# Second rows of odd inner tokens wait for the sum, first rows get two sets of buffers: a mixture-of-experts kernel on one core

## The chip, the core and the metric

The kernel runs on one core of one Trainium2 chip. The engines of the core work in parallel, each through its own list of instructions, and wait for each other through semaphores: TensorE (PE, matmuls and transposes), VectorE (DVE), ScalarE (ACT), GpSimd (POOL, here mostly for gathers and scatters of rows) and SyncE (SP, loads and stores). ScalarE issues stores too. Sixteen DMA engines move the data. The metric is the time of one execution on the device in microseconds; lower is better.

## The reference

The input is 4096 tokens of 256 numbers. A gated attention block comes first; this case does not touch it. Then comes a block of three routed linear layers, with eight experts each, of which every token takes two:

```python
def _moe_linear(x, router_w, expert_w):
    logits = x @ router_w.T
    vals, idx = jax.lax.top_k(logits, K)          # K = 2
    probs = jax.nn.softmax(vals, axis=-1)
    onehot = jax.nn.one_hot(idx, n_exp, dtype=x.dtype)
    combine = jnp.einsum('tk,tke->te', probs, onehot)
    for e in range(n_exp):
        out = out + combine[:, e:e + 1] * (x @ expert_w[e].T)
...
g = _moe_linear(xt, router_gate, w_gate)          # 256 -> 1024
u = _moe_linear(xt, router_up, w_up)              # 256 -> 1024
inter = jax.nn.silu(g) * u
d = _moe_linear(inter, router_down, w_down)       # 1024 -> 256
```

## The kernel before

**Tiles.** The tokens are cut into T = 32 tiles of 128; below, "token t" means such a tile. For each matrix the rows of all tokens are sorted by expert into NT = 71 tiles of 128 rows, so that a tile meets one expert. The products of the gate and up matrix go to DRAM in sorted order (`sorted_d[GATE]`, `sorted_d[UP]`). The place of a token's two rows in them is in `pos`: "first rows" are those of its first expert (column 0), "second rows" those of its second (column 1). Each is a gather of 128 x 1024 numbers, 512 KB, by an indirect DMA that GpSimd issues.

**An inner token.** For a token t the inner value is made from four such gathers: gate first and second rows, up first and second rows.
- ScalarE scales the first rows (L956 gate, L957 up; for even tokens only L954 up).
- VectorE adds the scaled second rows (L1804 gate, L1807 up). L1807 counts up the semaphore `c_u`.
- ScalarE takes the SiLU of the gate sum (L959), and VectorE multiplies both (L1817), which counts up `c_done`.
- The product is stored to `inter_d`. TensorE turns it (L1262), ScalarE copies it (L978), TensorE makes the logits of the third router (L1269), and VectorE picks two experts (from L1828 on).

Even tokens ("early") have their gate half done ahead of time, in `h_of`, a part of the area of `x_sb`, and need only the two gathers of the up matrix here; they have two sets of buffers and are gathered four tokens ahead. Odd tokens need all four gathers, have one set of four buffers (`in4[1][0]` to `in4[1][3]`) and are gathered two tokens ahead.

**The order of the work.** The order on each engine is written out by hand, one step for each tile. In the third matrix (`DOWN`), step s of TensorE turns the rows of tile s + 1 (L1225), makes the first half of the product of tile s (L1251), turns token t = s + 14 in the middle of it (L1262), makes the second half and then the logits. This holds for s = 2 to 17, so tokens 16 to 31; the tiles up to number 24 can only hold rows of tokens 0 to 15 and so can run beside them. In the same step ScalarE does L978 of token t, then the scaling and SiLU of token t + 1, and then copies a finished product (L930). VectorE copies turned rows (L1879), makes the sums and the product of token t + 1, and picks the experts of token t. GpSimd, in step s, requests the rows of a later inner token (L735), waiting for `c_done` of the token whose buffers they go into, then the rows of tile s + 4 (L698), and scatters tile s - 1 to `y_d` (L741). A request that waits holds up all requests behind it on GpSimd.

**Names that the change touches.** `gather_products` (L722) issues an inner token's gathers, `inner` (L950) is ScalarE's part, `inner_part` (L1798) VectorE's. `c_got` counts landed gathers, 16 for each.

Of the kernel before, what the change touches and what calls it, by code (L numbers as in the profile page):

```python
# [28 lines left out]
P = 128  # L29
# [95 lines left out]

def next_in_set(t):
    return t + 4 if early(t) else t + 2


ROUTED_FROM = {GATE_B: 6, UP_A: 18, UP_B: 30, DOWN_A: max(INNER_A) + 1}  # L130
# [66 lines left out]
def block_kernel(nc, x_in, ln_g, ln_b, w_h, bh_value, bh_gate, w_qk, b_qk, os_gamma, os_beta, rel_emb, w_out,  # L197
                 b_out, r_gate, w_gate, r_up, w_up, r_down, w_down, bucket_in, out):
    with ExitStack() as ctx:
# [156 lines left out]
        class OneHots:  # L356


            def __init__(self, area):
# [11 lines left out]
        h_of = [x_flat[:, n * INNER:(n + 1) * INNER] for n in range(HELD_H)]  # L371
        second_y = [ring[:, b * INNER:(b + 1) * INNER] for b in range(2)]
        up_of = [in4[0][2:4], in4[0][0:2], in4[1][2:4]]
        out_in = [in8[:, c * 2 * INNER:(c + 1) * 2 * INNER].rearrange("p (t k d) -> p t k d", k=2, d=D)
                  for c in range(CHUNKS)]

# [46 lines left out]
        x1_stored, x1_back = sig("x1_stored"), sig("x1_back")  # L423
        c_y0, c_z0, c_g, c_h, c_done = sig("c_y0"), sig("c_z0"), sig("c_g"), sig("c_h"), sig("c_done")
        c_u = sig("c_u")
        c_t_mm, c_t_ready, c_log_mm, c_lg = sig("c_t_mm"), sig("c_t_ready"), sig("c_log_mm"), sig("c_lg")
        c_stored = [sig(f"c_stored{b}") for b in range(2)]

# [190 lines left out]
        def _(pool):  # L619
# [99 lines left out]
                    pool.indirect_dma_start(into, None, sorted_d[GATE][0:known, :],  # L719
                                            indexed(pos["gate"][:, t, k:k + 1])).then_inc(h_got[n % 2].sem, 16)  # L720

            def gather_products(t, ks=range(4)):  # L722

                if early(t):
                    ks = range(2, 4)
                    if t >= 4:
                        pool.wait_ge(c_done.sem, t - 4 + 1)
                elif t >= 2 and ks[0] == 0:
                    pool.wait_ge(c_done.sem, t - 2 + 1)
                known = (FIRST if t < HT else NT) * P  # L730
                for k in ks:
                    r = (GATE, UP)[k // 2]
                    at = pos[r.matrix][:, t, k % 2:k % 2 + 1]
                    into = up_of[inner_set(t)][k - 2] if k >= 2 else in4[1][k]
                    pool.indirect_dma_start(into, None, sorted_d[r][0:known, :],  # L735
                                            indexed(at)).then_inc(c_got[inner_set(t)].sem, 16)

            def scatter_rows(s):
                g = DOWN.base + s
# [45 lines left out]
            pool.wait_ge(h_g.sem, 2 * HELD_H)  # L785
            for s in range(2):
                gather_rows(DOWN.base + s)
            gather_products(HT + 1, range(2))
            for s in range(2, AHEAD_DOWN):
                gather_rows(DOWN.base + s)  # L790
            products_stored(DOWN.base - 1)
            gather_products(HT)
            gather_rows(DOWN.base + AHEAD_DOWN)
            gather_products(HT + 1, range(2, 4))
            gather_products(HT + 2)
            for s in range(1, NT):
                if s in INNER_DOWN and next_in_set(INNER_DOWN[s]) < T:
                    gather_products(next_in_set(INNER_DOWN[s]))
                if s + AHEAD_DOWN == SURE:
                    pool.wait_ge(routed.sem, DOWN_B.n + 1)  # L800
                    inter_stored(T)
                if s + AHEAD_DOWN < NT:
                    gather_rows(DOWN.base + s + AHEAD_DOWN)
                if s >= 1:
                    scatter_rows(s - 1)
# [3 lines left out]
        def _(act):  # L809
# [138 lines left out]
                    .then_inc(y_stored[g % Y_SLOTS].sem, 16)  # L948

            def inner(t):  # L950
                act.wait_ge(c_got[inner_set(t)].sem, got_inner(t))
                gate_0, up_0 = in4[1][0], up_of[inner_set(t)][0]
                if early(t):
                    act.activation(up_0, up_0, ACT.Copy, scale=comb["up"][:, 0, t:t + 1]).then_inc(c_z0.sem, 1)  # L954
                    return
                act.activation(gate_0, gate_0, ACT.Copy, scale=comb["gate"][:, 0, t:t + 1]).then_inc(c_y0.sem, 1)  # L956
                act.activation(up_0, up_0, ACT.Copy, scale=comb["up"][:, 0, t:t + 1]).then_inc(c_z0.sem, 1)  # L957
                act.wait_ge(c_g.sem, t // 2 + 1)
                act.activation(gate_0, gate_0, ACT.Silu).then_inc(c_h.sem, 1)  # L959
# [373 lines left out]
        def _(dve):  # L1333
# [463 lines left out]

            def inner_part(t):  # L1798
                b = t % 2
                gate_0 = h_of[t // 2 % HELD_H] if early(t) else in4[1][0]  # L1800
                up_0, up_1 = up_of[inner_set(t)]
                if not early(t):
                    dve.wait_ge(c_y0.sem, t // 2 + 1)
                    dve.scalar_tensor_tensor(out=gate_0, in0=in4[1][1], scalar=comb["gate"][:, 1, t:t + 1], in1=gate_0,  # L1804
                                             op0=ALU.mult, op1=ALU.add).then_inc(c_g.sem, 1)
                dve.wait_ge(c_z0.sem, t + 1)
                dve.scalar_tensor_tensor(out=up_0, in0=up_1, scalar=comb["up"][:, 1, t:t + 1],  # L1807
                                         in1=up_0, op0=ALU.mult, op1=ALU.add).then_inc(c_u.sem, 1)
                dve.wait_ge(c_u.sem, t + 1)
                if early(t):  # L1810
                    dve.wait_ge(h_made.sem, t // 2 + 1)
                else:
                    dve.wait_ge(c_h.sem, t // 2 + 1)
                if t >= 2:
                    dve.wait_ge(c_t_mm.sem, t - 2 + 1)
                    dve.wait_ge(c_stored[b].sem, 16 * (t // 2))
                dve.tensor_tensor(inter[b], gate_0, up_0, ALU.mult).then_inc(c_done.sem, 1)  # L1817
# [151 lines left out]
```

## Time and profile before

| | before |
|---|---|
| median of 3 runs | 1345.13 us |
| lowest, highest | 1338.93, 1345.42 us |
| profiled execution | 1342.18 us |
| its span | 1340.4 us |
| mean granted TensorE clock | 0.979 of full speed |
| PE busy | 1248.6 us, 93% |
| VectorE, ScalarE, GpSimd busy | 596.2, 462.9, 443.6 us |
| moved by DMA | 331.66 MB, 247 GB/s |

The times come from three runs of the same program; the profile is one more execution, 1342.18 us long, whose first and last instruction are 1340.4 us apart. All places in the trace are counted in microseconds from the first instruction. The stage that the change touches is the third matrix beside the inner tokens 16 to 31, about 945 to 1080 us. In a row of the timeline, what stands in brackets is the time that the engine was idle before it and what released it.

### The profile page before, as it was taken

Reading aid. Unit: us, or ns where it says so; the run is one execution under the profiler, and the core shown is the slowest. Engines: PE = TensorE matmul, PEld = TensorE weight load, DVE = VectorE, ACT = ScalarE, POOL = GpSimd, SP = SyncE. Lnnn points to the kernel's source line nnn. Section 1 sums busy time; section 2 is a strip of 40 time slices with the busy share of each in tenths; the row PEclk is TensorE's granted clock in tenths of the full one; section 3 lists DMA queues with packets and bytes.
Section 4 is the critical chain, followed back from the end, with each engine's and each line's share of the span. In section 5 each row is a group of like instructions: output and inputs, shape, how many; then the busy total and the mean of one; then the engine's idle time right before and its main releaser. Section 6 shows DMA issues by size and latency. Waiting matters only on the chain.

```text
span 1340.4 us, 18683 instructions
## 1 busy us (share of the span) xinstructions
PE 1248.6 (93%) x5412; PEld 813.1 (61%) x5412; DVE 596.2 (44%) x1549; ACT 462.9 (35%) x819; POOL 443.6 (33%) x451
## 2 busy tenths in 40 slices
PE   4999999997999999999999997999888899999992
PEld 2445547886544444444455554544777798888882
DVE  6455333559445662222244453572455572112323
ACT  2343331331312222434244453443344432222322
POOL 3000010111321223443435435341665525444430
PEclk9999999999999999999999998999999999999996
DMA  6222264451894459796799999897898865575545
GB/s 202 115 94 94 94 265 166 161 209 33 321 357 170 173 184 315 278 364 237 282 408 407 413 360 394 316 338 272 340 332 332 307 267 178 156 279 168 179 140 200
DMA packets 95602, 331.66 MB, mean 247 GB/s; under 512 B 13824, under 2 KB 27008, under 8 KB 86048
## 3 DMA queue, kind: packets, MB, share of 16 engines
q0 software_dynamic: 38880, 132.28, 28.6%
q1 hardware_dynamic: 25664, 101.41, 20.2%
q10 hardware_dynamic: 30976, 96.90, 18.2%
q8 instruction: 49, 0.80, 0.2%
q14 instruction: 33, 0.27, 0.1%
HBM read 200.65 MB, written 129.89 MB: 247 GB/s over the span
## 4 chain that ended last, share of the span: by engine, by line
PE 71%; DMA 15%; DVE 6%; ACT 3%; POOL 2%; issue 2%; ACTq 0%; DVEq 0%; POOLq 0%; SPq 0%
PE bank L1251 41%; DMA arena<-sorted,pos_up 7%; DMA sorted<-arena 6%; PE bank L1225 5%; PE bank L1071 4%; PE bank L1065 4%; PE bank L1137 3%; PE bank L1126 2%; PE bank L1123 2%; PE bank L1093 2%; POOL arena L735 2%; PE bank L1269 2%; PE bank L1262 1%; DVE arena L1817 1%; PE bank L1059 1%
## 5 line engine op out<-in xcount | busy, mean ns | idle before, releaser
L1251 PE MATMUL bank<-arena 128*128 x2272 | 782.6, 490 | 8.0 <-ACT arena L915 6.8
L1251 PEld LDWEIGHTS bank<-arena 128*128 128x128 f32 x2272 | 417.0, 192 | 234.4 <-issue 208.5
L1795 DVE COPY arena<-bank 128x512 f32<-128x512 f32 x142 | 98.1, 691 | 284.6 <-PE bank L1251 184.8
L704 POOL DMA_INDIRECT arena<-x_d,ids x142 | 137.9, 971 | 220.9 <-PE bank L1225 151.6
L936 ACT ACTIVATE arena<-bank 128x512 f32<-128x512 f32 x142 | 84.7, 597 | 332.9 <-PE bank L1251 238.6
L1225 PEld LDWEIGHTS bank<-ident,arena 128*128 128x128 f32 x852 | 105.1, 145 | 64.1 <-issue 56.6
L1225 PE MATMUL bank<-ident,arena 128*128 128x128 f32 x852 | 130.2, 275 | 6.8 <-DMA arena<-x_d,ids 5.2
L915 ACT ACTIVATE arena<-bank 128x256 f32<-128x256 f32 (+1 forms) x213 | 96.5, 453 | 67.7 <-PE bank L1225 66.3
L1879 DVE COPY arena<-bank 128x512 f32<-128x512 f32 x65 | 44.9, 691 | 147.3 <-PE bank L1225 146.6
L741 POOL DMA_INDIRECT y_d<-arena,slots x71 | 72.4, 1019 | 114.0 <-ACT arena L930 107.3
L698 POOL DMA_INDIRECT arena<-inter_d,ids x71 | 69.3, 976 | 60.1 <-issue 19.8
L735 POOL DMA_INDIRECT arena<-sorted,pos_up x64 | 63.5, 992 | 56.9 <-DVE arena L1817 19.9
L930 ACT ACTIVATE arena<-bank 128x256 f32<-128x256 f32 x71 | 27.2, 382 | 145.7 <-PE bank L1251 145.7
L1269 PEld LDWEIGHTS bank<-rd_sb,arena 128*128 128x128 f32 x512 | 62.2, 192 | 9.5 <-ACT arena L978 5.5
L1262 PE MATMUL bank<-ident,arena 128*128 128x128 f32 x256 | 36.7, 290 | 28.8 <-DVE lg L1828 14.5
L1269 PE MATMUL bank<-rd_sb,arena 128*128 128x8 f32 x512 | 59.2, 251 | 0.3 <-ACT arena L978 0.3
L1137 PE MATMUL bank<-arena 128*128 128x256 f32 x256 | 57.4, 382 | 1.6 <-DVE arena L1479 1.6
L1071 PE MATMUL bank<-arena 128*128 128x512 f32 x128 | 56.5, 593 | 1.3 <-DVE arena L1436 1.3
L674 POOL TENSOR_SCALAR arena<-arena,gamma_col,beta_col 128x512 f32<-128x512 f32 x8 | 10.2, 1279 | 143.1 <-ACT arena L843 143.1
L1065 PE MATMUL bank<-arena 128*128 128x512 f32 x128 | 57.6, 603 | 0.0
L1262 PEld LDWEIGHTS bank<-ident,arena 128*128 128x128 f32 x256 | 30.6, 148 | 44.0 <-DVE arena L1817 40.0
L682 POOL TENSOR_TENSOR arena<-arena 128x1024 f32<-128x1024 f32 x8 | 18.9, 2372 | 113.6 <-ACT arena L870 113.6
(231 smaller groups left out, 1234.1 us busy)
## 6 DMA issues: line engine op xcount, KB each, us to landing
sorted<-arena ACTq DMA_DIRECT2D x142, 512.0 KB, 5.8
arena<-in_w_gate SPq DMA_DIRECT2D x16, 1024.0 KB, 8.4
arena<-in_w_up SPq DMA_DIRECT2D x16, 1024.0 KB, 8.3
inter_d<-arena ACTq DMA_DIRECT2D x32, 512.0 KB, 6.9
gate_d<-arena SPq DMA_DIRECT2D x8, 1024.0 KB, 3.9
v_d<-arena SPq DMA_DIRECT2D x8, 1024.0 KB, 3.9
arena<-gate_d SPq DMA_DIRECT2D x8, 1024.0 KB, 4.9
arena<-v_d SPq DMA_DIRECT2D x8, 1024.0 KB, 6.9
```

Source lines behind the costliest of these rows:

```text
L704: pool.indirect_dma_start(rows_in[b], None, x2_d[0:known, :], indexed(ids[r][:, s:s + 1]))\
L735: pool.indirect_dma_start(into, None, sorted_d[r][0:known, :], indexed(at)).then_inc(c_got[inner_set(t)].sem, 16)
L915: ins = act.activation(rows_t[g % 2][:, 0:w], bank[2 * (g % 2)][:, 0:w], ACT.Copy)
L936: ins = act.activation(y[:, 0:512], bank[4 + 2 * (g % 2)][:, :], ACT.Copy)
L1065: ins = pe.matmul(bank[3 + c % 2][:, :], wh_sb[:, k, HID + c * P:HID + (c + 1) * P], nt_s[b][:, k, :], start=(k == 0), stop=(k == KD - 1))
L1071: ins = pe.matmul(bank[5 + s % 2][:, :], nt_s[b][:, k, s * P:(s + 1) * P], wh_sb[:, k, 0:HID], start=(k == 0), stop=(k == KD - 1))
L1137: ins = pe.matmul(bank[4 + h][:, (s % 2) * D:(s % 2 + 1) * D], gated[c][:, s * P:(s + 1) * P], wo_sb[:, c, :], start=(c == 0), stop=(c == ...
L1225: ins = pe.transpose(bank[2 * (g % 2) + k // 4][:, (k % 4) * P:(k % 4 + 1) * P], rows[:, k * P:(k + 1) * P], ident[:, :])
L1251: ins = pe.matmul(bank[4 + 2 * (g % 2) + h][:, 0:w], rows_t[g % 2][:, k * P:(k + 1) * P], w_sb_all[:, ds(slab * SLAB + (k * width + h * w) ...
L1262: ins = pe.transpose(bank[first + 2 * (k // 4)][:, (k % 4) * P:(k % 4 + 1) * P], inter[t % 2][:, k * P:(k + 1) * P], ident[:, :])
L1269: ins = pe.matmul(bank[first][:, 0:E], inter_t[:, k * P:(k + 1) * P], rd_sb[:, k, :], start=(k == 0), stop=(k == KI - 1))
L1795: dve.tensor_copy(y_s[g % Y_SLOTS][:, 512:1024], bank[5 + 2 * (g % 2)][:, :])\
```

## The change

Three things change, for the odd tokens of the second half only (17, 19, ... 31; `late_odd`). Their first rows get two sets of buffers, used in turn: the old ones, and one made of `h_of[0]` (free once token 16 is done) and `y_s[2]` (free once the last up product is stored). They are gathered four tokens ahead, when the product of the token before in the same set is done. The second rows keep their one set; they are gathered two tokens ahead as before, but wait for `c_u` (the sums are made, the second rows are read) and not for `c_done` (the product is made). And the first and second rows have semaphores of their own.

```diff
+def late_odd(t):
+    return t >= HT and not early(t)
+def odd_turn(t):
+    return (t - HT) // 2
...
+        first_of = [(in4[1][0], in4[1][2]), (h_of[0], y_s[2])]
+        def first_rows(t):
+            if early(t):
+                return h_of[t // 2 % HELD_H], up_of[inner_set(t)][0]
+            return first_of[odd_turn(t) % 2 if late_odd(t) else 0]
...
-            def gather_products(t, ks=range(4)):
+            def gather_products(t):
+                ks = range(4)
...
+            def gather_first(t, k):
+                n = odd_turn(t)
+                if n == 0:
+                    pool.wait_ge(c_done.sem, HT)
+                if n == 1:
+                    pool.wait_ge(c_done.sem, HT + 1)
+                if n >= 2:
+                    pool.wait_ge(c_done.sem, t - 4 + 1)
+                r = (GATE, UP)[k]
+                pool.indirect_dma_start(first_rows(t)[k], None, sorted_d[r][0:NT * P, :],
+                                        indexed(pos[r.matrix][:, t, 0:1])).then_inc(odd_first[n % 2].sem, 16)
+            def gather_second(t, k):
+                if t >= HT + 2:
+                    pool.wait_ge(c_u.sem, t - 2 + 1)
+                r = (GATE, UP)[k]
+                pool.indirect_dma_start(in4[1][2 * k + 1], None, sorted_d[r][0:NT * P, :],
+                                        indexed(pos[r.matrix][:, t, 1:2])).then_inc(odd_second.sem, 16)
...
-            gather_products(HT + 1, range(2))
+            gather_first(HT + 1, 0)
+            gather_second(HT + 1, 0)
...
-            gather_products(HT + 1, range(2, 4))
+            gather_first(HT + 1, 1)
+            gather_second(HT + 1, 1)
             gather_products(HT + 2)
             for s in range(1, NT):
-                if s in INNER_DOWN and next_in_set(INNER_DOWN[s]) < T:
-                    gather_products(next_in_set(INNER_DOWN[s]))
+                if s in INNER_DOWN:
+                    t = INNER_DOWN[s]
+                    if early(t) and t + 4 < T:
+                        gather_products(t + 4)
+                    if not early(t) and t + 2 < T:
+                        for k in range(2):
+                            gather_second(t + 2, k)
+                    first = HT + 3 if t == HT else t + 4
+                    if late_odd(first) and first < T:
+                        for k in range(2):
+                            gather_first(first, k)
...
             def inner(t):
-                act.wait_ge(c_got[inner_set(t)].sem, got_inner(t))
-                gate_0, up_0 = in4[1][0], up_of[inner_set(t)][0]
+                if late_odd(t):
+                    n = odd_turn(t)
+                    act.wait_ge(odd_first[n % 2].sem, 32 * (n // 2 + 1))
+                    act.wait_ge(odd_second.sem, 32 * (n + 1))
+                else:
+                    act.wait_ge(c_got[inner_set(t)].sem, got_inner(t))
+                gate_0, up_0 = first_rows(t)
```

The first place where GpSimd's order changes is around token 16. Before, on GpSimd, from the scatter of tile 0 on (`sorted0` is the gate matrix's, `sorted1` the up matrix's, `y_d` the scatters, `inter_d` the rows of the third matrix; in brackets the semaphores waited for):

```order
L741 DMA y_d<-arena,slots 17281x256 [waits y_ready]
L735 DMA arena<-sorted1,pos_up 128x1024 [waits c_done]
L735 DMA arena<-sorted1,pos_up 128x1024
L698 DMA arena<-inter_d,ids2 128x1024 [waits turned_mm]
L741 DMA y_d<-arena,slots 17281x256 [waits y_ready]
L735 DMA arena<-sorted0,pos_gate 128x1024 [waits c_done]
L735 DMA arena<-sorted0,pos_gate 128x1024
L735 DMA arena<-sorted1,pos_up 128x1024 x2
L698 DMA arena<-inter_d,ids2 128x1024 [waits turned_mm]
L741 DMA y_d<-arena,slots 17281x256 [waits y_ready]
```

The same place after the change, on GpSimd (L768 is a gather of first rows, L776 one of second rows, `x_sb` holds `h_of[0]`):

```order
L782 DMA y_d<-arena,slots 17281x256 [waits y_ready]
L755 DMA arena<-sorted1,pos_up 128x1024 [waits c_done]
L755 DMA arena<-sorted1,pos_up 128x1024
L768 DMA x_sb<-sorted0,pos_gate 128x1024 [waits c_done]
L768 DMA arena<-sorted1,pos_up 128x1024 [waits c_done]
L717 DMA arena<-inter_d,ids2 128x1024 [waits turned_mm]
L782 DMA y_d<-arena,slots 17281x256 [waits y_ready]
L776 DMA arena<-sorted0,pos_gate 128x1024 [waits c_u]
L776 DMA arena<-sorted1,pos_up 128x1024 [waits c_u]
L768 DMA arena<-sorted0,pos_gate 128x1024 [waits c_done]
L768 DMA arena<-sorted1,pos_up 128x1024 [waits c_done]
L717 DMA arena<-inter_d,ids2 128x1024 [waits turned_mm]
```

The first rows of token 19 moved in front of one gather of rows and one scatter; of the four gathers that waited for token 17's product, two now wait for its sums, and the two behind them are already those of token 21.

In ScalarE's part, before, an odd token's scaling waits for one semaphore:

```order
L978 ACTIVATE arena<-bank7 128x512
L956 ACTIVATE arena<-arena,comb_gate 128x1024 [waits c_got2]
L957 ACTIVATE arena<-arena,comb_up 128x1024
L959 ACTIVATE arena<-arena 128x1024 [waits c_g]
L930 ACTIVATE arena<-bank4 128x256 [waits y_scattered0,y_mm]
```

After, on ScalarE, for a token of the second set (its gate rows lie in `x_sb`):

```order
L1035 ACTIVATE arena<-bank7 128x512
L1013 ACTIVATE x_sb<-x_sb,comb_gate 128x1024 [waits odd_second,odd_first1]
L1014 ACTIVATE arena<-arena,comb_up 128x1024
L1016 ACTIVATE x_sb<-x_sb 128x1024 [waits c_g]
L982 ACTIVATE arena<-bank4 128x256 [waits y_scattered0,y_mm]
```

Nothing moved on ScalarE; the one wait became two, and the buffers alternate.

## Rows read from the trace of the kernel before

**Rows 1.** Section 1 of the page: busy time, share of the span, instructions.
```profile
PE 1248.6 (93%) x5412; PEld 813.1 (61%) x5412; DVE 596.2 (44%) x1549; ACT 462.9 (35%) x819; POOL 443.6 (33%) x451
```
**Rows 2.** Chain of waits, 1011 to 1028 us: start, length, what.
```profile
1011.62 1.24 DVE arena L1817
1013.12 0.96 POOL arena L735
...
1016.87 8.13 DMA arena<-sorted,pos_up
1025.02 1.16 ACT arena L956
1026.20 1.30 DVE arena L1804
```
**Rows 3.** Busy time by stretch, from one odd token's L1262 to the next.
```profile
core 0: us, PE busy (x) PEld busy (x) DVE busy (x) ACT busy (x) POOL busy (x), PEclk, DMA share, GB/s
962.25:980.33 18.08, 14.04 (x97) 12.85 (x96) 8.70 (x17) 8.08 (x12) 8.96 (x10) 1.00 0.95 387
980.33:996.17 15.84, 15.76 (x96) 14.08 (x97) 9.20 (x19) 8.08 (x12) 11.24 (x10) 0.89 0.91 320
996.17:1013.07 16.90, 14.08 (x96) 12.88 (x97) 9.11 (x19) 8.08 (x12) 10.18 (x10) 1.00 0.96 354
1013.07:1030.17 17.10, 14.08 (x97) 12.88 (x97) 9.11 (x20) 8.08 (x12) 10.16 (x10) 1.00 0.87 324
1030.17:1046.68 16.51, 14.08 (x97) 12.88 (x97) 9.11 (x20) 8.08 (x12) 10.18 (x10) 1.00 0.91 334
1046.68:1062.96 16.28, 14.07 (x96) 12.87 (x97) 9.10 (x19) 8.08 (x12) 8.29 (x8) 1.00 0.77 276
1062.96:1078.79 15.83, 15.74 (x97) 14.31 (x97) 9.12 (x20) 8.08 (x12) 9.93 (x10) 0.89 0.87 315
```
**Rows 4.** Waits, 962.25 to 1078.79 us, of PE and POOL: in all, times, longest.
```profile
PE bank L1262 <- DVE lg L1828: 14.5, 5, 4.0
...
POOL arena L735 <- DVE arena L1817: 27.8, 7, 6.4
```
**Rows 5.** Timeline of PE, transposes of tokens 20, 21 and 22.
```profile
988.98 1.04 PE L1262 MATMUL bank<-ident,arena 128*128 128x128 f32 x8
...
996.17 1.06 PE L1262 MATMUL bank<-ident,arena 128*128 128x128 f32 x8
...
1003.14 1.04 PE L1262 MATMUL bank<-ident,arena 128*128 128x128 f32 x8
```
**Rows 6.** Timeline of DVE, token 25.
```profile
1027.41 1.28 DVE L1807 SCALAR_TENSOR_TENSOR arena<-arena,comb_up 128x1024 f32<-128x1024 f32 x1
1028.72 1.22 DVE L1817 TENSOR_TENSOR arena<-arena 128x1024 f32<-128x1024 f32 x1
```
**Rows 7.** Timeline of POOL, 957 to 966 us and one row at 992 us.
```profile
957.23 0.94 POOL L698 DMA_INDIRECT arena<-inter_d,ids  x1 [0.30 <-issue]
958.47 1.33 POOL L741 DMA_INDIRECT y_d<-arena,slots  x1 [0.30 <-issue]
961.64 0.96 POOL L735 DMA_INDIRECT arena<-sorted,pos_gate  x1 [1.85 <-DVE arena L1817]
...
965.38 0.93 POOL L735 DMA_INDIRECT arena<-sorted,pos_up  x1 [0.30 <-issue]
...
992.51 1.85 POOL L741 DMA_INDIRECT y_d<-arena,slots  x1 [0.31 <-issue]
```
**Rows 8.** All gathers from the sorted products, 940 to 1080 us.
```profile
DMA to landing us min/median/max: 5.0/6.2/10.7
```
**Rows 9.** Busy time by stretch, two stretches of full DMA engines, columns as Rows 3.
```profile
962.00:975.00 13.00, 13.00 (x93) 12.18 (x93) 5.06 (x13) 4.08 (x7) 9.21 (x10) 1.00 1.03 418
...
1034.00:1042.00 8.00, 8.00 (x59) 7.54 (x59) 3.35 (x9) 2.15 (x4) 6.31 (x6) 1.00 1.00 378
```
**Rows 10.** Timeline of ACT, the first scaling of token 19.
```profile
975.18 1.15 ACT L956 ACTIVATE arena<-arena,comb_gate 128x1024 f32<-128x1024 f32 x1 [3.84 <-DMA arena<-sorted,pos_up]
```

More of the change, by code:

```diff
@@ L425, in block_kernel @@
         c_u = sig("c_u")
+        odd_first, odd_second = [sig(f"odd_first{b}") for b in range(2)], sig("odd_second")
         c_t_mm, c_t_ready, c_log_mm, c_lg = sig("c_t_mm"), sig("c_t_ready"), sig("c_log_mm"), sig("c_lg")
@@ L727, in gather_products @@
                         pool.wait_ge(c_done.sem, t - 4 + 1)
-                elif t >= 2 and ks[0] == 0:
+                elif t >= 2:
                     pool.wait_ge(c_done.sem, t - 2 + 1)
@@ L1799, in inner_part @@
                 b = t % 2
-                gate_0 = h_of[t // 2 % HELD_H] if early(t) else in4[1][0]
-                up_0, up_1 = up_of[inner_set(t)]
+                gate_0, up_0 = first_rows(t)
+                up_1 = up_of[inner_set(t)][1]
                 if not early(t):
```

## The prediction, made before the changed kernel ran

> **What bounds the kernel now.** I read the busy shares first: TensorE is busy for 93% of the span [rows 1], so only the few places where it stands still can give time back. In the order of time, the chain of waits comes next. Between 958 and 1062 us it leaves TensorE and repeats one loop, once for each odd inner token of the second half: VectorE's product, GpSimd's gathers, a DMA, ScalarE's scaling, VectorE again [rows 2]. So this loop, not TensorE, sets the pace there. One turn covers two token tiles and two tiles of the third matrix.
>
> I then cut the stretch at the starts of L1262 for the odd tokens (17, 19, ... 31), which gives seven intervals: 18.08, 15.84, 16.90, 17.10, 16.51, 16.28 and 15.83 us, 116.5 in all [rows 3]. In that stretch TensorE waits 14.5 us in five pieces, each put down to VectorE's copy of logits, which stands right behind the late product on VectorE; GpSimd waits 27.8 us in seven pieces for that same product [rows 4].
>
> What an interval costs when no rows are late is also in the trace. From the transposes of token 20 to those of token 21 it is 996.17 - 988.98 = 7.19 us, and from there to those of token 22 it is 1003.14 - 996.17 = 6.97 us [rows 5]: 14.16 us for a pair. The 7.19 holds ScalarE's and VectorE's own chain for an odd token (L978, L956, L1804, L959, L1817), which the change leaves as it is. A check: the second interval is 15.84 us with TensorE at a mean clock of 0.89, its busy time 15.76 us against 14.08 us in the intervals at full clock [rows 3]. That is 1.68 us of slow clock, and 15.84 - 1.68 = 14.16.
>
> **What the old loop is made of.** The product begins at 1011.62; GpSimd's first of four gathers begins at 1013.12, the last at 1016.87, and its data is down 8.13 us later; L956 then starts at 1025.02 [rows 2]. From product to product it is 17.1 us (the next one starts at 1028.72, [rows 6]).
>
> **The change, part by part.**
> - Second rows wait for c_u (L1807) and not for c_done (L1817). L1807 begins 1.31 us ahead of L1817 [rows 6], so the gathers may start 1.3 us sooner.
> - Two gathers stand between the sum and the next use, not four. A step on GpSimd takes 1.25 us (961.64 to 965.38 is three of them) [rows 7], so the last one starts 2.5 us sooner in its turn.
> - The first rows (1 MB of the 2 MB) are requested behind the second rows and four tokens ahead. They wait for c_done of the token just summed, which comes 1.3 us after c_u, while the two second gathers occupy GpSimd for 2.5 us; that wait costs nothing.
> - Added semaphore waits on ScalarE: two in place of one. No row shows the price of a wait that is already met; it lies between nothing and 0.3 us, the pause in front of a GpSimd step that waits for nothing [rows 7], so up to 1.5 us over five intervals. I take nothing, since L956 is not seen to pause where its rows are early: the 7.19 us of [rows 5] hold such a case. The count of gathers, scatters and bytes is the same.
>
> The new loop from sum to sum: 0.3 us to the first gather, 1.25 to the second, its landing time L, then L956, L1804 and L1807 (1.16 + 1.30 + 1.28). Together 5.3 + L. It stays under 14.16 us as long as L is under 8.8 us. Gathers of these tensors landed in 5.0 to 10.7 us, median 6.2 [rows 8]. With 6.2 the loop is 11.5 us and off the path. What is late next is TensorE's own work with the odd token's chain, at 14.16 us.
>
> GpSimd per pair: six gathers of halves, two of rows, two scatters, ten steps of 1.25 us are 12.5 us, plus one longer step (up to 1.85 us in place of 0.95 to 1.0, [rows 7]); about 13.4 us, under 14.16 but close. I put 0.1 us per interval on this.
>
> The DMA engines: six half gathers, two row gathers and two stores of 512 KB and two scatters of 128 KB are 5.5 MB a pair; the fifth interval moved 334 GB/s x 16.51 us = 5.51 MB [rows 3]. At 14.16 us that asks for 389 GB/s. Full stretches moved 418 GB/s (962 to 975) and 378 GB/s (1034 to 1042) [rows 9]. At 378 a pair takes 14.6 us; the excess of 0.4 us a pair piles up in the queue, and the 2.6 us between L = 6.2 and 8.8 hold five pairs of it. The last two intervals also carry fewer bytes, as the gathers run out.
>
> **The first interval does not gain.** The queue is already full there: 418 GB/s at a share of 1.03 from 962 to 975 [rows 9]. In the order of GpSimd's instructions the first rows of token 19 go ahead of one gather of rows and one scatter, and the last gather of its second rows then starts at 963.9 instead of 965.4: where GpSimd ended that scatter, at 959.8, two more steps (2.5 us), a pause of 0.3 and one gather of 1.25 now come before it [rows 7]. But the bytes ahead of the last one are the same as before, so it lands when it did, and L956 of token 19 starts at 975.2 as before [rows 10]. Bounds: no loss and no gain by the full queue, up to 2.5 us of loss if the queue empties before GpSimd's later requests, up to 18.08 - 14.16 = 3.9 us of gain if requests made earlier do land earlier. I take zero, since the row shows a full queue. TensorE's stop before 980 then stays and its slow clock after it too, so the second interval stays at 15.84 us, where nothing waited for rows.
>
> **The sum.** Intervals three to seven were 16.90 + 17.10 + 16.51 + 16.28 + 15.83 = 82.62 us. After: 5 x 14.16 = 70.80, plus 5 x 0.1 for GpSimd, 71.3. Gain 11.3 us. It contains the slow clock of the seventh interval (15.74 against 14.08 us busy, [rows 3]), which follows a stop of TensorE that goes. What comes behind token 31 (the last table, the rest of the third matrix's tiles, the output) is TensorE's or one serial chain and moves forward whole; I book no change. The profiled execution took 1342.18 us: 1330.9. The median of the three runs is 1345.13 us, 3 us above it, in a spread of 1338.93 to 1345.42; taken off the median it is 1333.8 us, which is my forecast.
>
> **A rule on the bandwidth.** The trace's full stretches moved 378 and 418 GB/s [rows 9]. The Trainium skill (DMA: Bandwidth & Descriptors, Specifications) gives an HBM limit of about 358 GB/s for each core. By it, an estimate, a pair could not take less than 5.5 MB / 358 = 15.4 us and the gain would be 5.6 us; the 418 GB/s of 962 to 975 speaks against it on one core running alone.
>
> **A rule on the landing time.** The rows say 5.0 us at the least, 6.2 in the middle [rows 8]. The Trainium skill (the same page, Anatomy of one DMA) fits a DMA of GpSimd as 2.0 us plus its bytes at 436 GB/s, 3.2 us for 512 KB. By the page the loop would be 8.5 us and by the row 11.5; both are under 14.16 and the sum is the same, but by the page no backlog of this size could bring the loop back, while by the row's longest time it does (below).
>
> **The rivals.**
> - *The DMA engines are the bound.* Share and rate of the third and fifth interval (0.96 at 354, 0.91 at 334 GB/s) make 367 to 369 GB/s at a share of one [rows 3]: 5.51 / 0.367 = 15.0 us a pair, five are 75.1, gain 7.5 us, 1337.6. For it: shares of 0.87 to 0.96 before anything is speeded up. Against it: 418 GB/s where the queue was deep, and the slack that absorbs it. The limit that the Trainium skill gives, above, would end near it.
> - *The queue is long and the wait returns.* With first rows, even rows and row gathers ahead of them the second rows land after the longest time seen, 10.7 us: 5.3 + 10.7 = 16.0 us, five are 80.2, gain 2.4 us, 1342.7. For it: the last gather of token 19 took 9.8 us. Against it: that was in the fullest queue of the stretch [rows 9].
> - *The first interval gains too* (its 3.9 us and the 1.68 us of slow clock after it): 16.9 us in all, 1328.2. For it: requests 1.5 us earlier; against it: the full queue.
> - *Slower: GpSimd becomes the bound by back-pressure.* With more in the queue a gather or scatter may hold GpSimd for 1.85 us and 0.3 us, 2.15 in place of 1.25 [rows 7]. Its ten steps decide from a mean of 1.65 us on (16.5 us a pair, the mean of the old intervals); at eight of ten long ones a pair is 19.7 us, five are 98.5, and the kernel 15.9 us slower, 1361. For it: the step of 1.85 us exists. Against it: in the fullest queue, from 961.64 to 965.38, the steps start 1.24 to 1.26 us apart.
>
> **How the numbers follow.** Forecast 0.53, DMA bound 0.17, long queue 0.13, first interval too 0.10, back-pressure 0.07. Half a per cent is 6.7 us, about what a measurement here tells from no change. Forecast, the first interval and three quarters of the DMA case are faster by more: 0.75. The rest of that case, and most of the long queue's, is within: 0.19. Slower 0.06. The range goes from 1327 (the larger gain, and a median of the after runs that falls as the runs before spread) to 1341 (a gain of 4 us, between the two queue cases).
>
> **What would show it.** Right: intervals three to seven between L1262 of odd tokens at 14.1 to 14.4 us, no wait of TensorE over 0.3 us in them, mean clock 1.00; ScalarE's L956 line of odd tokens following L978 at once; GpSimd's wait in front of the second gathers near 1 us; the first interval near 18 us and the second near 15.8. The forecast is wrong if DMA shares sit at 1.0 with intervals of 15 us, if the gather steps grow over 1.4 us, or if the first rows of token 19 push its second rows past 975.2.

## The result, and the profile after

The changed kernel took 1328.85 us (median of four runs, 1325.94 to 1333.78) against 1343.16 us for the kernel before (four runs, 1338.93 to 1345.42). The ratio is 0.9894, 95% interval 0.9862 to 0.9926: about 1.1% faster. The same kernel, run twice more beside the kernel before, gave 0.9908 (0.9886 to 0.9930) and 0.9901 (0.9861 to 0.9940).

| | before | after |
|---|---|---|
| median | 1343.16 us | 1328.85 us |
| profiled execution | 1342.18 us | 1333.78 us |
| its span | 1340.4 us | 1332.0 us |
| from token 17's L1262 to token 31's | 116.5 us | 105.3 us |

The profiled execution of after is the slowest of its four runs, so its trace holds 8.4 us of the 14.3 us between the medians. L1262 of before is L1319 now, L956 is L1013, L1807 is L1864 and L1817 is L1874; L735 has become L755 (even tokens and the start), L768 (first rows) and L776 (second rows).

The view that answers to [rows 3], busy time by stretch from one odd token's L1319 to the next, after the change:

```profile
core 0: us, PE busy (x) PEld busy (x) DVE busy (x) ACT busy (x) POOL busy (x), PEclk, DMA share, GB/s
963.00:981.65 18.65, 14.05 (x97) 12.85 (x96) 8.60 (x16) 8.08 (x12) 11.15 (x11) 1.00 1.03 416
981.65:997.50 15.85, 15.76 (x97) 14.27 (x97) 9.05 (x20) 8.08 (x12) 10.88 (x11) 0.89 0.99 366
997.50:1011.66 14.16, 14.07 (x97) 12.88 (x97) 9.04 (x20) 7.97 (x12) 11.11 (x11) 1.00 0.96 345
1011.66:1025.82 14.16, 14.07 (x96) 12.88 (x97) 9.04 (x19) 7.97 (x12) 11.11 (x11) 1.00 1.01 373
1025.82:1039.98 14.16, 14.08 (x96) 12.88 (x97) 9.04 (x19) 7.97 (x12) 11.11 (x11) 1.00 1.02 403
1039.98:1054.14 14.16, 14.07 (x96) 12.88 (x97) 9.04 (x19) 7.97 (x12) 9.55 (x9) 1.00 0.98 360
1054.14:1068.30 14.16, 14.08 (x97) 12.88 (x97) 9.04 (x20) 7.97 (x12) 8.03 (x8) 1.00 0.83 290
```

Five intervals are 14.16 us to the hundredth, with TensorE busy for 14.07 of it. The first two are 18.65 and 15.85 us, against 18.08 and 15.84 in [rows 3]: the second stands, the first is 0.57 us longer. The waits of TensorE in that stretch, which answer to [rows 4]: in all, times, longest.

```profile
PE bank L1319 <- DVE lg L1885: 4.6, 1, 4.6
```

Of five pieces one is left, the one in front of token 19. GpSimd's order in the middle, the timeline of POOL from token 23's second rows on:

```profile
1011.39 0.96 POOL L776 DMA_INDIRECT arena<-sorted,pos_gate  x1 [0.31 <-issue]
1012.66 0.94 POOL L776 DMA_INDIRECT arena<-sorted,pos_up  x1 [0.30 <-issue]
1013.90 0.94 POOL L768 DMA_INDIRECT x_sb<-sorted,pos_gate  x1 [0.30 <-issue]
1015.14 1.87 POOL L768 DMA_INDIRECT arena<-sorted,pos_up  x1 [0.30 <-issue]
...
1022.38 1.57 POOL L717 DMA_INDIRECT arena<-inter_d,ids  x1 [0.30 <-issue]
...
1025.56 0.96 POOL L776 DMA_INDIRECT arena<-sorted,pos_gate  x1 [0.30 <-issue]
```

From the first L776 of one token to that of the next it is 14.17 us and every pause is 0.3 us: GpSimd waits for no semaphore here, with two long steps of ten (what they wait for is shown in the last section). The 27.8 us that it waited in [rows 4] are gone but for 9.2 us at three places. Its second-row gathers land early; all L776 between 975 and 1056 us:

```profile
DMA to landing us min/median/max: 5.9/6.5/7.6
```

Token 19's second rows do not; all L776 between 956 and 966 us:

```profile
DMA to landing us min/median/max: 10.0/10.9/11.9
```

The last of them began at 964.53 us and landed 11.9 us later, which is longer than any time in [rows 8].

The sum of the trace: the stage gives 11.2 us (116.54 - 105.30). It starts 0.75 us later than before (963.00 against 962.25), and what follows token 31 is 2.1 us longer (1332.0 - 1068.3 = 263.7 against 261.6). Most of the 2.1 is TensorE's clock behind the stop for the last table, where the columns are as above. Before:

```profile
1117.50:1127.50 10.00, 9.92 (x57) 8.89 (x58) 1.38 (x2) 1.96 (x4) 6.83 (x7) 1.00 0.86 256
```

And after, the same place:

```profile
1107.30:1117.30 10.00, 9.91 (x45) 8.36 (x46) 1.38 (x2) 1.58 (x3) 6.83 (x7) 0.83 0.78 249
```

A mean clock of 0.83 over 10 us is 1.7 us of work lost. 11.2 - 0.75 - 2.1 is the 8.4 us between the two profiled executions.

### The profile page after: what moved, and what is told of

It is laid out like the page before. It is cut to its first block, busy times and chain, and to the rows that moved or that the text cites. A ratio compares the mean times of both kernels' runs of the same rounds, so it can differ in the third digit from the quotient of the medians.

```text
span 1332.0 us, 18691 instructions
## 1 busy us (share of the span) xinstructions
PE 1249.2 (94%) x5412; PEld 812.8 (61%) x5412; DVE 595.3 (45%) x1549; ACT 462.0 (35%) x819; POOL 449.7 (34%) x451
## 4 chain that ended last, share of the span: by engine, by line
PE 78%; DMA 12%; DVE 4%; POOL 2%; issue 2%; ACT 1%; ACTq 0%; DVEq 0%; POOLq 0%; SPq 0%
PE bank L1308 46%; DMA sorted<-arena 8%; PE bank L1282 6%; PE bank L1128 4%; PE bank L1122 4%; PE bank L1194 3%; PE bank L1326 3%; PE bank L1183 2%; DMA arena<-sorted,pos_up 2%; PE bank L1180 2%; PE bank L1150 2%; PE bank L1319 2%; PE bank L1116 1%; PE bank L1103 1%; PE bank L1211 1%
## 5 line engine op out<-in xcount | busy, mean ns | idle before, releaser
L1282 PEld LDWEIGHTS bank<-ident,arena 128*128 128x128 f32 x852 | 105.1, 145 | 64.5 <-issue 56.5
L782 POOL DMA_INDIRECT y_d<-arena,slots x71 | 71.8, 1011 | 116.7 <-ACT arena L982 110.3
L755 POOL DMA_INDIRECT arena<-sorted,pos_up x48 | 45.2, 942 | 52.9 <-DVE arena L1874 20.8
L1864 DVE SCALAR_TENSOR_TENSOR arena<-arena,comb_up 128x1024 f32<-128x1024 f32 x32 | 41.0, 1282 | 30.0 <-ACT arena L1011 30.0
L1319 PE MATMUL bank<-ident,arena 128*128 128x128 f32 x256 | 36.2, 288 | 17.8 <-DVE arena L1874 12.5
```

The costliest lines, as they stand in the source:

```text
L782: pool.indirect_dma_start(y_d[:, :], indexed(slots[:, s:s + 1]), y_down[s % OUT_SLOTS], None)\
L1282: ins = pe.transpose(bank[2 * (g % 2) + k // 4][:, (k % 4) * P:(k % 4 + 1) * P], rows[:, k * P:(k + 1) * P], ident[:, :])
```

## The experiments

**Once more the changed kernel.** No edit.

> The changed kernel once more, in more rounds beside the kernel before, since its gain (14.3 us by medians, 8.4 us between the two profiled executions) is larger in one measure than in the other. Theory: the stage of the odd tokens gives 11.2 us (five intervals of 14.16 us for 16.5 on average, 0.6 us lost in the first), the rest is spread between executions: intervals 14.16 us again, ratio 0.990 to 0.993. Rival: something outside the stage got faster too, ratio 0.989 or lower, with a stage elsewhere in the trace that is shorter by 2 us or more.

Measured: 1330.92 us (six runs) against 1345.02 (23 runs), ratio 0.9908 (0.9886 to 0.9930). Seven intervals: 18.42, 15.85, then 14.16 five times (one 14.17), 105.1 us. The stage accounts for 11.5 of the 14.1 us between the medians. The stage began at 958.1 us here (token 17) and at 963.0 in the first trace: several microseconds arise before it, from one execution to the next. There is one trace of the kernel before, so every gain of the stage in this text is against its 116.54 us.

**Only the sums.** First rows keep one set and are requested two tokens ahead, behind the second rows.

```diff
-            return first_of[odd_turn(t) % 2 if late_odd(t) else 0]
+            return first_of[0]
...
-                if n >= 2:
-                    pool.wait_ge(c_done.sem, t - 4 + 1)
+                if n >= 1:
+                    pool.wait_ge(c_done.sem, t - 2 + 1)
...
-                    first = HT + 3 if t == HT else t + 4
-                    if late_odd(first) and first < T:
-                        for k in range(2):
-                            gather_first(first, k)
+                        for k in range(2):
+                            gather_first(t + 2, k)
```

> Only the second rows follow the sums; first rows have one set, requested two tokens ahead behind the second rows. Theory (loop of waits): 0.3 us, four steps to the last gather (3.75), its landing 8 us, 3.74 us of ScalarE and VectorE: 15.8 us an interval, 1.1 us less than before, gain of 4 to 6 us on the kernel before. Rival (the two buffer sets are not needed, the earlier start is what counts): 14.2 us intervals and the whole gain of 11 to 14 us.

Measured: 1341.82 us (ten runs), ratio 0.9979 (0.9959 to 0.9998), about 3 us. Intervals 16.50, 15.79, 15.79, 16.44, 15.67, 16.34 and 15.30, 111.8 us in all. In the chain of waits of this kernel the DMA of the last gather is back:

```profile
1014.97 7.87 DMA arena<-sorted,pos_up
...
1022.87 1.16 ACT arena L1009
```

The loop of waits gives its interval about as expected (intervals three to seven average 15.9 us, 15.8 were expected, 16.5 is the kernel before), and the rival is out. The gain of 3 us is under the 4 to 6 that I expected: the earlier start alone is worth about 0.6 us an interval, not 1.1.

**Only the sets.** Two sets of first rows, the second rows wait for the product.

```diff
-                    pool.wait_ge(c_u.sem, t - 2 + 1)
+                    pool.wait_ge(c_done.sem, t - 2 + 1)
```

> Two sets of first rows, but the second rows wait for the last product as before. Theory: the loop is 1.31 us longer than in the changed kernel: 6.6 us plus a landing time of 6.5 us is 13.1 us, up to 7.6 us makes 14.2: still hidden, intervals 14.16 to 14.4 us, the whole gain. Rival (following the sums carries part of the gain): intervals of 15.0 to 15.5 us, half of the gain or less.

Measured: 1329.30 us (four runs), ratio 0.9897 (0.9871 to 0.9923). Intervals 18.36, 15.83, then 14.16 to 14.17 five times, 105.0 us. The whole gain without the sums. With the sets in place the wait for the sums buys nothing: the loop is 6.6 us plus a landing time, and here that was, for all L776 between 975 and 1056 us,

```profile
DMA to landing us min/median/max: 5.5/6.2/6.5
```

so at most 13.1 us.

**The sets, but in the wrong order.** Same buffers, same bytes, same steps; GpSimd requests the first rows in front of the second rows.

```diff
-                    if not early(t) and t + 2 < T:
-                        for k in range(2):
-                            gather_second(t + 2, k)
                     first = HT + 3 if t == HT else t + 4
                     if late_odd(first) and first < T:
                         for k in range(2):
                             gather_first(first, k)
+                    if not early(t) and t + 2 < T:
+                        for k in range(2):
+                            gather_second(t + 2, k)
```

> Two sets of first rows and the early wait in name, but GpSimd requests the first rows (four ahead) in front of the second rows (two ahead). Same bytes, same steps, same buffers. Theory: the last second-row gather starts where the fourth gather started before, so intervals are 16.3 to 17.1 us and the gain is 0 to 1 us. Rival (what counts is that half of the bytes is taken out of the turn ahead of time, or the DMA rate): intervals near 14.2 to 15 us.

Measured: 1344.61 us (ten runs), ratio 0.9994 (0.9976 to 1.0013): no gain. Intervals 20.29, 16.83, 17.08, 16.95, 16.91, 17.04, 17.07. The chain of waits of this kernel, one turn:

```profile
1013.99 1.24 DVE arena L1874
...
1015.48 0.96 POOL x_sb L768
...
1016.75 0.94 POOL arena L768
...
1018.00 0.94 POOL arena L776
...
1019.24 7.92 DMA arena<-sorted,pos_up
...
1027.24 1.16 ACT arena L1013
```

The product releases two gathers of first rows, which nobody needs for four tokens, and the second rows' last gather starts at 1019.24, the fourth in its turn, as in [rows 2]. So neither the second set by itself nor asking for half of the bytes ahead of time gives the time; it is the place in GpSimd's order. In this trace the stage is even 5.6 us longer than in the kernel before (122.2 against 116.5 us), mostly in the first interval, which lay outside what I expected.

**An extra step on GpSimd.** For each odd token a small gather (128 KB) into a spare tile that nobody reads.

```diff
+                    if not early(t):
+                        if t > HT + 1:
+                            pool.wait_ge(extra_got[0].sem, 16 * odd_turn(t))
+                        pool.indirect_dma_start(extra_rows[0][:, :], None, x2_d[0:TOK, :],
+                                                indexed(ids[UP][:, 0:1])).then_inc(extra_got[0].sem, 16)
```

> The changed kernel, with one more small gather (128 KB into a spare tile that nobody reads) for each odd token behind its first-row requests, eight in all. In the changed kernel GpSimd has no idle time left in the intervals in the middle: ten steps take 14.16 us with two of them long (1.9 and 1.6 us). Theory (the long steps are GpSimd held by a full queue; the time belongs to the DMA engines): the extra step of 1.25 us takes time from the long ones, intervals grow by the bytes alone, to 14.2 to 14.7 us. Rival (GpSimd is the bound by its own steps): intervals grow by a whole step, to 15.3 to 15.5 us, and the kernel loses 5 to 7 us on the changed one.

Measured: 1332.95 us (six runs), ratio 0.9934 (0.9911 to 0.9958). Intervals 19.94, 16.76, 14.17, 15.75, 14.88, 14.30, 14.16. The third to the fifth, where all steps are there, average 14.9, between the two expectations. By ratio the kernel is 3.5 to 5.4 us slower than the changed one in its first two comparisons; the first two intervals lost time too. The fourth, busy time of this kernel, columns as above:

```profile
1010.23:1025.98 15.75, 14.07 (x96) 12.88 (x97) 9.04 (x20) 8.08 (x12) 12.40 (x12) 1.00 0.96 351
```

There GpSimd's steps follow each other without a wait for 15.75 us (from the gather at 1011.20 to that at 1026.95), two of them still long (1.87 and 1.91 us). The long ones did not shrink to make room there, and the DMA engines moved less (351 GB/s) than in the fourth interval of the changed kernel (373). So in that interval GpSimd is the bound. In the fifth only one step is long (1.86 us; the other took 1.04). Counted on GpSimd itself, from the first L778 of one token to that of the next (L776 in the changed kernel), the three turns from 994.85 us on take 16.35, 15.75 and 14.90 us, against 15.11, 14.17 and 14.16 from 996.28 us on in the changed kernel: 1.2 us more on average, about the whole step. One extra step of 1.25 us is more than the changed kernel has room for; TensorE lost only a part of it, since GpSimd was not behind at first.

**The bytes in front of token 19.** Three kernels on the first two intervals, edits on the changed kernel. In the first, token 20's gathers go behind token 19's second rows:

```diff
-                    if early(t) and t + 4 < T:
+                    if early(t) and t + 4 < T and t != HT:
                         gather_products(t + 4)
                     if not early(t) and t + 2 < T:
                         for k in range(2):
                             gather_second(t + 2, k)
+                    if t == HT + 1:
+                        gather_products(HT + 4)
```

> The changed kernel, with token 20's two gathers (1 MB) requested behind token 19's second rows instead of in front. Theory (the first interval is bound by the bytes that stand in the queue ahead of token 19's last gather): 1.05 MB less at 415 GB/s, 2.5 us: first interval 15.9 to 16.4 us in place of 18.5, TensorE's stop before token 19 2 us or less, the second interval 14.2 to 15.9 us, 2 to 4 us faster than the changed kernel. Rival (it is bound by a latency after GpSimd's request): the last gather starts at most 2.5 us sooner, but not before the sums of token 17; first interval over 17.5 us.

In the second, SyncE holds back the last expert's down weights:

```diff
             sp.wait_ge(c_got[inner_set(HT)].sem, got_inner(HT))
+            sp.wait_ge(c_done.sem, HT + 4)
             load_expert(E - 1, w_down)
```

> The changed kernel, with the load of the last expert's down weights (1 MB) held back until token 19 is done. Theory (bytes in the queue): up to 2.5 us less in the first interval, less if the load had drained by then; 16.0 to 17.5 us. Rival (the weights' own queue takes nothing from the gathers): 18.4 us as before.

And both edits together:

> Both edits together. Theory (bytes in the queue): first interval 14.2 to 15 us, no slow clock in the second (14.2 us): 4 to 6 us faster than the changed kernel, 16 to 19 us faster than the kernel before. Rival (latency): as the changed kernel, within 1 us in these two intervals.

Measured:

| kernel | ratio (interval) | first, second, third interval | all seven |
|---|---|---|---|
| token 20 behind | 0.9894 (0.9864 to 0.9924) | 14.50, 17.24, 14.16 us | 102.5 us |
| weights at token 19 | 0.9874 (0.9849 to 0.9899) | 14.13, 18.07, 15.84 us | 104.7 us |
| both | 0.9915 (0.9896 to 0.9934) | 14.13, 18.02, 15.84 us | 104.6 us |

Each edit takes 4 us or more out of the first interval, more than I expected, and each gives part or most of it back in the second or third: now token 21's rows are late. I had expected the second to stay or fall, and by its ratio the kernel with both edits is not faster than the changed one, which was not run beside these three. Where the 4 us come from is seen in the landing of token 19's second rows; in the kernel with the weights at token 19, all L777 (its line for those gathers) between 956 and 966 us:

```profile
DMA to landing us min/median/max: 7.0/7.2/7.3
```

The last one landed after 7.3 us in place of 11.9, with the same 8.7 us between tokens 16 and 17 and the request as long behind token 17's transposes (1.4 and 1.5 us). That is 4.6 us for 1.05 MB, which at 416 GB/s are only 2.5 us. So the load does delay the gathers, but its bytes at the full rate explain about half; the rest stays open. Busy time of "both", second interval, columns as above:

```profile
971.16:989.18 18.02, 14.08 (x96) 12.88 (x97) 9.04 (x19) 8.08 (x12) 12.36 (x12) 1.00 1.02 399
```

The DMA engines are full there, now with the weights that were held back to just this place (their load was issued at 971.02 us). With token 20's gathers behind and the weights where they were, it is GpSimd too: it waits for no semaphore from 962 to 990 us, starts token 21's last gather at 979.17 and sees it land 9.8 us later.

**The weights out of the way.** The same hold, but until token 28 is done; with and without the move of token 20's gathers.

```diff
+            sp.wait_ge(c_done.sem, HT + 13)
```

> The changed kernel, with token 20's gathers behind token 19's second rows, and the load of the last expert's down weights (1 MB) held back until token 28 is done, where the queue has room. Before this run, moving the even gathers alone left 14.5 and 17.2 us in the first two intervals, moving the weights to token 19 alone 14.1, 18.1 and 15.8, both together 14.1, 18.0 and 15.8. Theory (a backlog of about 2 MB of bytes from before the stage is worked off at the DMA engines' rate, and either edit only puts the wait off to the next odd token): with 1 MB really out of the way the second interval falls by 2.5 us, to 14.2 to 15 us, seven intervals in 99.1 to 101 us against 105.1 in the changed kernel. Rival (a latency of GpSimd's own requests, long steps included, sets the second interval): it stays at 17 to 18 us, the seven intervals at 102 us or more.

> Only the weights held back until token 28 is done; token 20's gathers in front as in the changed kernel. Theory (bytes): the first interval falls as it did when the weights were held back to token 19 (14.1 us), and the second now has no weights in front of token 21's rows: 14.2 to 15.5 us in place of 18.1. Rival: second interval 17 us or more.

Measured: with token 20 behind, 1328.06 us, ratio 0.9884 (0.9861 to 0.9907), intervals 14.13, 15.94, 14.16 four times and 14.78, 101.5 us; the second interval lies between the two expectations. With the weights alone, 1327.14 us, ratio 0.9888 (0.9858 to 0.9918), and all seven intervals are 14.13 to 14.17, 99.1 us; TensorE does not wait at all in them. Its first two, columns as above:

```profile
965.59:979.72 14.13, 14.05 (x98) 12.86 (x96) 7.76 (x15) 7.97 (x12) 10.80 (x11) 1.00 1.02 411
979.72:993.88 14.16, 14.07 (x97) 12.88 (x97) 9.04 (x20) 7.97 (x12) 11.11 (x11) 1.00 1.00 390
```

This speaks for bytes. In the changed kernel the first two intervals moved 18.65 us x 416 and 15.85 us x 366 GB/s, 13.6 MB; here 5.8 + 5.5, 11.3 MB, with the DMA engines as full. But the weights are 1 MB of these 2.3 MB, and this execution had help: token 17 stood 9.72 us behind token 16, against 8.67 us in the first trace of the changed kernel, so the queue had 1 us more to drain.

**The two best side by side**, that last kernel and the changed one:

> The kernel with only the last weights held back (all seven intervals 14.16 us, 99.1 us in all) once more, beside the changed kernel on the same chip, to see whether its 6 us shorter stage shows in whole times. Theory: it does, 5 to 7 us below the changed kernel's median, ratio to the kernel before 0.985 to 0.989. Rival: the spread of several microseconds that arises before the stage, or a later wait, hides it: within 3 us of the changed kernel.

> The changed kernel on the same chip as the run above. Theory: ratio to the kernel before 0.990 to 0.992, seven intervals in 105 us. Rival: as fast as the kernel above, within 3 us.

Measured: 1325.23 us (six runs, ratio 0.9868, 0.9829 to 0.9907) against 1328.64 us (six runs, 0.9901, 0.9861 to 0.9940). 3.4 us, between the two expectations, and the intervals overlap. The traces say why: held back, this time, 14.14, 15.60, then 14.16, 100.5 us; the changed kernel 15.94, 14.17, then 14.16, 100.9 us. Here the changed kernel lost only 1.8 us in the first interval. The view of its busy time there:

```profile
963.84:979.78 15.94, 14.05 (x97) 12.85 (x96) 7.71 (x14) 8.08 (x12) 10.17 (x11) 1.00 1.03 418
```

It is the same rate as in the first trace (416), for 2.7 us less: 6.7 MB in place of 7.8. In this execution token 17 stood 9.97 us behind token 16, not 8.67, so the queue had longer to drain; TensorE's granted clock was 0.50 of full speed from 955 to 960 us, and 0.70 in the first trace. The traces sort by this distance. At 8.4 to 8.7 us the first two intervals were 18.4 to 18.7 and 15.8 to 15.9 us in the changed kernel ("only the sets" included), 14.14 and 15.60 with the weights held back. At 9.7 to 10.0 us they were 15.94 and 14.17 in the changed kernel, 14.13 and 14.16 with the weights held back. So holding them back gave 4.5 us of the stage in the first case and 1.8 us in the second, and seven intervals of 14.16 came in one trace of its two. That the distance is the cause is argued from these six traces; no run changed it by itself. The kernel that holds the weights back beats the kernel before in both of its comparisons; that it beats the changed kernel too is likely by these medians but not proved.

## Why the prediction was right

*The loop of waits.* Right. The order alone decides: with the first rows in front, 17.0 us an interval and no gain; behind, 14.16.

*The floor.* The sum put five intervals at 14.16 plus 0.1 us. They were 14.16: 82.62 - 70.80 = 11.8 us and not 11.3. The term of 0.1 us for GpSimd was nought. Its reason was half right: ten steps were put at 13.4 us with one long step and took 14.17 with two. They fill the interval and do not exceed it, and the extra step shows that they soon would. The sign "GpSimd's wait in front of the second gathers near 1 us" did not come: it was 0.3 us at the two tokens in the middle (the first L776 at 1011.39 and 1025.56 us).

*Landing time.* 6.5 us at the median and 7.6 at most from 975 us on, taken as 6.2, with 8.8 allowed. Right for the five intervals that it was meant for; the queue was nearly full (0.96 to 1.02 in the third to sixth) and the longest time of [rows 8] did not come back there. In the first interval it was passed: 11.9 us.

*The two parts of the change.* The prediction credited both and did not say that either would do. "Only the sets" has the whole gain, "only the sums" about a fifth by its time. The 1.3 us could have been seen as idle in the prediction's own terms: 5.3 + 1.3 + 6.2 = 12.8 is under 14.16.

*The first two intervals.* Booked at no change; the first trace had them 0.57 and 0.01 us longer, the second 0.34 and 0.01. Part of this was a mark for being wrong: token 19's scaling, L1013, began at 976.51 us and not by 975.2; 0.75 us of that is the later start of the stage, the other 0.6 us are real. The last gather did start where the prediction put it (964.53 with the stage 0.75 us later, 963.9 was said) but did not land when it had before. The cause, bytes in a full queue, is shown by the held-back weights in kind, not in size. That the intervals stay at 18 and 15.8 us was right for two traces of the changed kernel out of three; in the third they were 15.94 and 14.17, nearly the rival "the first interval gains too", to which I had given 0.10. It seems a matter of what the execution brings into the stage, not of the change alone.

*The size.* 11.3 us were forecast; 14.3, 14.1 and 16.7 us stand between the medians of the three comparisons, by ratio 12.4 to 14.2 us. The stage gives 11.2, 11.5 and 15.6 us in the three traces. Two terms were off: the 0.5 us for GpSimd, and the first two intervals, which gave 3.8 us in one trace of three. What follows token 31 was put at nothing: it was 2.1 us longer in the first trace, 0.3 and 0.1 us in the others. What is left, 1 to 3 us, is of the size of the spread before the stage; I cannot say where it is.

*The rivals.* The DMA rate was not the limit: 403 GB/s in the fifth interval, where the case had 367. The HBM limit of about 358 GB/s for each core that the Trainium skill gives (DMA: Bandwidth & Descriptors, Specifications) did not bind this core, which ran alone: it held 416 GB/s for 18.65 us. The queue did not bring the wait back. Back-pressure was the wrong name for the long steps: steps of 1.6 to 1.9 us were one in ten and are two in ten, a mean of 1.42 us with the pause, but they wait for VectorE and not for the queue (last section), so the price of that rival, eight of ten, had no ground. The prediction called itself wrong from 1.4 us on; that mark was put too low, since ten such steps just fit into 14.16.

## What to carry to other kernels

When a queue is served in order, ask of every request whether something needed sooner stands behind it. Half of the gathers here could wait two tokens longer, and the gain came only once they stood behind the others; with the same buffers and the old order there was none. The second set is what lets them stand there. Work out the length of the loop of waits before cutting it: once it is under the floor of the busiest engine, a further cut is worth nothing. And a load that has no hurry (1 MB of weights here) is better kept out of the place where the queue is full, and not put just behind it; in the stage this gave 1.8 to 4.5 us, in whole times it is not proved.

## What was not expected of the hardware

*GpSimd's long steps.* In the middle of the stage one gather or scatter in five holds GpSimd for 1.56 to 1.95 us in place of 0.95, in the changed kernel as regularly as a clock; before the change it was one in ten. They do not come from a full queue: from 960 to 975 us in the changed kernel the DMA engines moved 414 to 419 GB/s at a share of 1.03, and no step there took more than 1.31 us. They come from VectorE. The two long steps of the middle, each behind the VectorE instruction that was running when it began:

```profile
1014.91 1.28 DVE L1864 SCALAR_TENSOR_TENSOR arena<-arena,comb_up 128x1024 f32<-128x1024 f32 x1 [1.59 <-ACT arena L1011]
1015.14 1.87 POOL L768 DMA_INDIRECT arena<-sorted,pos_up  x1 [0.30 <-issue]
...
1021.86 1.28 DVE L1861 SCALAR_TENSOR_TENSOR arena<-arena,comb_gate 128x1024 f32<-128x1024 f32 x1 [2.52 <-ACT arena L1013]
1022.38 1.57 POOL L717 DMA_INDIRECT arena<-inter_d,ids  x1 [0.30 <-issue]
```

VectorE's instructions end at 1016.19 and 1023.14 us, the steps at 1017.01 and 1023.95, each 0.8 us later. The same holds for every step of 1.1 us or more that starts between 940 and 1085 us in the fourteen traces, 204 of 204: a sum or a product of VectorE with two 128 x 1024 inputs was running when it started, and the step ended 0.80 to 0.89 us after that instruction. No such step occurs without one, and a plain copy on VectorE lengthens none in the two main traces. So GpSimd stands still until VectorE's instruction ends and then does most of its own step. In the middle of the changed kernel this costs 0.9 + 0.6 us a turn; without it ten steps would take about 12.6 us (an estimate, 14.17 less these two), and GpSimd would have slack. No run moved VectorE's instructions away from GpSimd's steps to test this.

*The clock after a stop.* How long TensorE stood does not alone tell whether its clock falls. Two places in the kernel before, timeline of PE:

```profile
1030.17 1.06 PE L1262 MATMUL bank<-ident,arena 128*128 128x128 f32 x8 [3.02 <-DVE lg L1828]
...
1062.96 1.94 PE L1262 MATMUL bank<-ident,arena 128*128 128x128 f32 x8 [2.21 <-DVE lg L1828]
```

After a stop of 3.0 us the transposes took 1.06 us (2.4 GHz), after one of 2.2 us they took 1.94 us (1.2 GHz), and the slow clock cost 1.7 us. So a stop taken away is worth its length and sometimes 1.7 us more.
